# Second layer's mixer and attention kept in feature rows: statistics by matmul with ones, roots spread by matmul, norms and gates folded into weights

## What was changed

The d and e stages are written anew so that less goes over token rows.

- The mixer's modulation (times 1 + ca, plus sa) is done by ScalarE as it takes the transposed tiles out of PSUM, and a second pass of ScalarE writes the squares. Before, GpSimd did it in token rows.
- Sums of squares are taken by TensorE, with the squares as the stationary operand and one column of ones as the moving one. The root comes back as one value per token and is spread over all partitions by matmuls of its column, broadcast, with the identity.
- The first layer norm of the attention is not applied to rows: its weights, its bias and the subtraction of the mean are folded into the weights (QWC, QWB), and the root is applied to the product (e_qv). The second is folded into the router's weights in the same way (RTC, RTB); the normalised rows are still made for the experts.
- The gate ga is folded into the projection's weights (PJG) and into a diagonal matrix (DGA), so that the projection comes out in token rows with x1 added.
- The folded weights are made once, ahead of the stages of layer 1, and the scheduler's table and graph are changed to fit.

```diff
+        def qkv_weight():
+            return TW[:, T_Q0:T_Q0 + 2, :].rearrange("p a b -> p (a b)")[:, 0:QKV]
...
-        B_ORDER = ("c_w c_x "
-                   "d_ve d_rs d_xn d_ht d_ve2 d_rs2 d_nt d_tp d_nf d_x1 d_tp2 d_x1t d_ve3 d_rs3 d_n2t d_tp3 d_n2 d_fc d_g d_pj d_u d_bk d_x "
-                   "e_ve e_rs e_xn e_mod e_ve2 e_rs2 e_n1 e_tp e_l1 e_qk e_qv e_dd e_e e_ao e_at e_aot e_pj e_h1 e_rs3 e_n2 e_tp2 "
-                   "e_l2 e_lg e_top e_cn e_rk e_oh e_tab e_tac").split()
+        C_ORDER = "c_w c_x d_ve d_rs d_xn d_tp d_hq d_hf".split()
+        D_ORDER = "d_ms d_ve2 d_rs2 d_bc d_nf d_x1 d_xq d_ms3 d_ve3 d_rs3 d_bc3 d_n2 d_fc d_g d_pj d_x e_ve e_rs e_xn e_tp e_hf e_hq".split()
+        E_ORDER = "e_ms e_ve2 e_rs2 e_qv e_dd e_e e_ao e_at e_aot e_pj e_h1 e_ve3 e_rs3".split()
+        R_ORDER = "e_top e_cn e_rk e_oh e_tab e_tac".split()
...
+            for m, name in enumerate(C_ORDER):
+                task(name, c, (C_ORDER[m - 1], c) if m else None)
+            for m, name in enumerate(D_ORDER):
+                task(name, c, (D_ORDER[m - 1], c) if m else ("d_hq", c))
+            needs["d_nf", c].append(("d_hf", c))
+            needs["d_xq", c].append(("d_hf", c))
+            task("e_mod", c, ("e_xn", c))
+            for m, name in enumerate(E_ORDER):
+                task(name, c, (E_ORDER[m - 1], c) if m else ("e_hq", c))
+            task("e_qk", c, ("e_ms", c))
+            needs["e_qv", c].append(("e_qk", c))
+            needs["e_h1", c].append(("e_mod", c))
+            task("e_tp2", c, ("e_h1", c))
+            task("e_l2", c, ("e_tp2", c))
+            task("e_lg", c, ("e_l2", c))
+            task("e_n2", c, ("e_rs3", c))
+            for m, name in enumerate(R_ORDER):
+                task(name, c, (R_ORDER[m - 1], c) if m else ("e_lg", c))
+            needs["e_top", c].append(("e_rs3", c))
...
-            def rms(c, dst, src, rs, done):
-
-                act.wait_ge(rs.of[c], rs.nth)
-                for n, t in enumerate(tiles(c)):
-                    last = nc.scalar.activation(dst(n), src(n), ACT.Copy, scale=RS[:, t:t + 1])
-                last.then_inc(done.of[c], 1)
+            def st_d_hq(c):
+                b = c // CPB
+                act.wait_ge(d_tp.of[c], d_tp.nth)
+                nc.scalar.activation(SQ[c % 2], PS[:, by(c), :], ACT.Square, scale=MF[:, 1, CA, b:b + 1],
+                                     bias=MF[:, 1, SA, b:b + 1]).then_inc(d_hq.of[c], 1)
+
+            def st_d_hf(c):
+                b = c // CPB
+                evacuate(d_tp, d_hf, c, hc(c), by(c), MF[:, 1, CA, b:b + 1], MF[:, 1, SA, b:b + 1])
+
+            def st_d_xq(c):
+                act.wait_ge(d_x1, c + 1)
+                act.wait_ge(d_ms.of[c], d_ms.nth)
+                nc.scalar.activation(SQ[c % 2], X1[c % 2], ACT.Square).then_inc(d_xq.of[c], 1)
+
+            def st_e_hf(c):
+                b = c // CPB
+                evacuate(e_tp, e_hf, c, hc(c), by(c), MF[:, 1, CB, b:b + 1], SBC[:, b:b + 1])
+
+            def st_e_hq(c):
+                b = c // CPB
+                nc.scalar.activation(SQ[c % 2], PS[:, by(c), :], ACT.Square, scale=MF[:, 1, CB, b:b + 1],
+                                     bias=SBC[:, b:b + 1]).then_inc(e_hq.of[c], 1)
...
-            def st_e_l1(c):
-                evacuate(e_tp, e_l1, c, hc(c), bx(c), COL[:, L1W:L1W + 1], COL[:, L1B:L1B + 1])
-
-            def st_e_qv(c):
-                for n in range(TPC // 2):
-                    act.wait_ge(e_qk, (TPC // 2) * c + n + 1)
-                    t = TPC * c + 2 * n
-                    nc.scalar.activation(QV[:, t:t + 2, :], PS[:, by(c) - n, 0:2 * QKV].rearrange("p (t n) -> p t n", t=2),
-                                         ACT.Copy).then_inc(e_qv, 1)
...
+                evacuate(e_tp2, e_l2, c, hc(c), by(c), 1.0)
...
+                mm(2, ON[:, :], QWC[:, :], cols=slice(0, QKV))
+                mm(2, ON[:, :], RTC[:, :], cols=slice(QKV, QKV + NE))
+                mm(2, ON[:, :], MF[:, 1, SBT, :], cols=slice(QKV + NE, QKV + NE + B))
+                mm(3, COL[:, L1B:L1B + 1].to_broadcast([P, P]), qkv_weight(), cols=slice(0, QKV))
+                mm(3, COL[:, L2B:L2B + 1].to_broadcast([P, P]), RT[:, :], cols=slice(QKV, QKV + NE))
...
             def st_d_tp(c):
-                pe.wait_ge(d_nt.of[c], d_nt.nth)
-                turn_tiles(bx(c), lambda n: HT[:, TPC * c + n, :])
+                pe.wait_ge(d_xn.of[c], d_xn.nth)
                 turn_tiles(by(c), lambda n: xn(c, n)).then_inc(d_tp.of[c], 1)
-            def st_d_tp2(c):
-                pe.wait_ge(d_x1, c + 1)
-                turn_tiles(bx(c), lambda n: X1[c % 2][:, n * P:(n + 1) * P]).then_inc(d_tp2.of[c], 1)
-
-            def st_d_tp3(c):
-                pe.wait_ge(d_n2t.of[c], d_n2t.nth)
-                turn_tiles(by(c), lambda n: xn(c, n)).then_inc(d_tp3.of[c], 1)
+            def sums(src, bank, c, at=0):
+
+                for n in range(TPC):
+                    last = mm(bank, src[:, n * P:(n + 1) * P], ON[:, 0:1], cols=slice(at + n, at + n + 1))
+                return last
+
+            def st_d_ms(c):
+                pe.wait_ge(d_hq.of[c], d_hq.nth)
+                sums(SQ[c % 2], bx(c), c).then_inc(d_ms.of[c], 1)
+
+            def st_d_ms3(c):
+                pe.wait_ge(d_xq.of[c], d_xq.nth)
+                sums(SQ[c % 2], by(c), c).then_inc(d_ms3.of[c], 1)
+
+            def spread(rs, bank, done, c):
+
+                pe.wait_ge(rs.of[c], rs.nth)
+                for n, t in enumerate(tiles(c)):
+                    last = mm(bank, RS[:, t:t + 1].to_broadcast([P, P]), ID[:, :], cols=slice(n * P, (n + 1) * P))
+                last.then_inc(done.of[c], 1)
...
             def st_d_pj(c):
-                for j in range(NF):
-                    pe.wait_ge(d_g, NF * c + j + 1)
-                    last = mm(bx(c), TW[:, T_P0 + j, :], G1[c % 2][:, j, :], start=(j == 0), stop=(j == NF - 1))
+                b = c // CPB
+                pe.wait_ge(d_g, NF * (c + 1))
+                for n in range(TPC):
+                    at = slice(n * P, (n + 1) * P)
+                    mm(bx(c), X1[c % 2][:, at], DGA[:, b, :], stop=False, cols=at)
+                    for j in range(NF):
+                        last = mm(bx(c), G1[c % 2][:, j, at], PJG[:, b, j, :], start=False, stop=(j == NF - 1), cols=at)
                 last.then_inc(d_pj.of[c], 1)
-            def st_d_bk(c):
-                pe.wait_ge(d_u, c + 1)
-                turn_tiles(by(c), lambda n: U2[c % 2][:, n * P:(n + 1) * P]).then_inc(d_bk.of[c], 1)
-
             def st_e_tp(c):
-                pe.wait_ge(e_n1.of[c], e_n1.nth)
-                turn_tiles(bx(c), lambda n: xn(c, n)).then_inc(e_tp.of[c], 1)
+                pe.wait_ge(e_xn.of[c], e_xn.nth)
+                turn_tiles(by(c), lambda n: xn(c, n)).then_inc(e_tp.of[c], 1)
+
+            def st_e_ms(c):
+                pe.wait_ge(e_hq.of[c], e_hq.nth)
+                sums(hc(c), bx(c), c)
+                sums(SQ[c % 2], bx(c), c, TPC).then_inc(e_ms.of[c], 1)
             def st_e_qk(c):
-                pe.wait_ge(e_l1.of[c], e_l1.nth)
                 for n in range(TPC // 2):
+                    if n:
+                        pe.wait_ge(e_ve2.of[c], e_ve2.nth)
                     for m in range(2):
                         i = 2 * n + m
-                        last = mm(by(c) - n, hc(c)[:, i * P:(i + 1) * P], TW[:, T_Q0:T_Q0 + 2, :].rearrange("p a b -> p (a b)")[:, 0:QKV],
-                                  cols=slice(m * QKV, (m + 1) * QKV))
+                        last = mm(by(c) - n, hc(c)[:, i * P:(i + 1) * P], QWC[:, :], cols=slice(m * QKV, (m + 1) * QKV))
                     last.then_inc(e_qk, 1)
...
             def st_e_tp2(c):
-                pe.wait_ge(e_n2.of[c], e_n2.nth)
-                turn_tiles(by(c), lambda n: NX[:, TPC * c + n, :]).then_inc(e_tp2.of[c], 1)
+                pe.wait_ge(e_h1, c + 1)
+                turn_tiles(by(c), lambda n: HT[:, TPC * c + n, :]).then_inc(e_tp2.of[c], 1)
...
+            def st_mod_w(_):
+
+                dve.wait_ge(tw2_done, 1)
+                dve.wait_ge(small_in, 16 * 18)
+                V.tensor_scalar(QWC[:, :], qkv_weight(), COL[:, L1W:L1W + 1], None, ALU.mult)
+                V.tensor_scalar(RTC[:, :], RT[:, :], COL[:, L2W:L2W + 1], None, ALU.mult).then_inc(modw, 1)
...
+                V.scalar_tensor_tensor(QWC[:, :], PS[:, 2, 0:QKV], -1.0 / D, QWC[:, :], ALU.mult, ALU.add)
+                V.scalar_tensor_tensor(RTC[:, :], PS[:, 2, QKV:QKV + NE], -1.0 / D, RTC[:, :], ALU.mult, ALU.add)
+                V.scalar_tensor_tensor(SBC[:, :], PS[:, 2, QKV + NE:QKV + NE + B], -1.0 / D, MF[:, 1, SBT, :], ALU.mult, ALU.add)
+                V.tensor_copy(QWB[:, :], PS[:, 3, 0:QKV])
+                V.tensor_copy(RTB[:, :], PS[:, 3, QKV:QKV + NE])
...
+                for b in range(B):
+                    for j in range(NF):
```

(111 more changed lines are left out.)

41 lines of the change are left out of this document (18 added, 23 removed).

## The program it belongs to

```python
# mixer of layer 1, on h = ln(x) * (1 + ca) + sa
normed = rmsnorm(h) * input_norm_w
hs = scan(a, normed)                      # h_t = a * h_(t-1) + normed_t, along the sequence
x1 = h + hs * c_out + normed * d_skip
n2 = rmsnorm(x1) * ff_norm_w
x = x + ga * (x1 + silu(n2 @ fc_w.T) @ proj_w.T)

# attention and experts of layer 1, on h = ln(x) * (1 + cb) + sb
q, k, v = split(layer_norm(h, ln1_w, ln1_b) @ qkv_w.T)   # 16 heads of 8, 4 groups of k and v
h1 = h + attention(q, k, v) @ proj_weight.T               # the sequence axis has 2 entries: the batch
y = layer_norm(h1, ln2_w, ln2_b)
logits = y @ router_weight                                # 8 experts, top 2, with a capacity
x = x + gb * (h1 + experts(y, top_2(softmax(logits))))
```

## Baseline

| what | us |
|---|---|
| median of three runs | 533.7 |
| lowest and highest | 530.39, 535.83 |
| profiled execution's own time | 535.99 |
| its span | 534.0 |
| PE busy | 386.2 (72%) |
| DVE busy | 286.1 (54%) |
| POOL busy | 238.3 (45%) |
| ACT busy | 198.8 (37%) |

### Profiler output for the unedited kernel

One profiled execution on the slowest core, in us unless ns is written; L12 is line 12 of the kernel. 1 busy time (PEld: TensorE's weight loads), 2 busy tenths in 40 slices (PEclk: granted clock), 3 DMA queues, 4 the chain that ended last, 5 costly groups with the idle time before them and its releaser, 6 DMA issues.

```text
span 534.0 us, 7806 instructions
## 1 busy us (share of the span) xinstructions
PE 386.2 (72%) x2248; PEld 311.5 (58%) x2248; DVE 286.1 (54%) x1162; ACT 198.8 (37%) x520; POOL 238.3 (45%) x242
## 2 busy tenths in 40 slices
PE   2569889889999999837899754269878553787500
PEld 2325647667888976737788644247667452576400
DVE  5996573572137571237555487975585847211112
ACT  1023331127865542325756402048743010344200
POOL 3022210025255202787566387275873056654072
PEclk9999957699999999996999956559987675588755
DMA  4462412064467844252867111137642024368422
GB/s 123 124 218 87 130 43 61 1 208 141 122 188 213 236 136 147 82 185 71 242 199 199 53 48 46 22 100 167 182 118 91 0 68 143 91 193 212 136 54 64
DMA packets 54157, 66.00 MB, mean 124 GB/s; under 512 B 9143, under 2 KB 38308, under 8 KB 54116
## 3 DMA queue, kind: packets, MB, share of 16 engines
q1 hardware_dynamic: 49124, 55.28, 33.8%
q0 software_dynamic: 4992, 10.23, 8.9%
HBM read 56.32 MB, written 15.47 MB: 134 GB/s over the span
## 4 chain that ended last, share of the span: by engine, by line
PE 47%; DVE 20%; POOL 13%; DMA 8%; issue 7%; ACT 3%; SPq 0%; POOLq 0%; ACTq 0%; DVEq 0%
PE PS L971 42%; POOL YG L739 7%; DMA RF<-tokens,XIX 5%; PE PS L976 3%; POOL RF L739 3%; POOL RS L689 2%; DVE PA L1564 2%; PE PS L1166 2%; DVE XN L1314 2%; DMA outs<-RF 1%; DVE ST L1295 1%; DMA YG<-outs,YIX 1%; DVE YG L1681 1%; DVE PB L1567 1%; DMA COL<-in_L_attn_a_log_dram 1%
## 5 line engine op out<-in xcount | busy, mean ns | idle before, releaser
L739 POOL DMA_INDIRECT RF<-tokens,XIX x92 | 91.8, 998 | 124.2 <-PE PS L1166 65.6
L971 PE MATMUL PS<-RF,RE 128*128 128x128 f32 x552 | 88.0, 300 | 7.7 <-ACT RF L863 3.3
L739 POOL DMA_INDIRECT YG<-outs,YIX x64 | 62.6, 979 | 58.3 <-DMA outs<-RF 40.6
L971 PE MATMUL PS<-RE 128*128 128x128 f32 x552 | 84.5, 292 | 4.4 <-DVE RF L1674 3.2
L971 PEld LDWEIGHTS PS<-RF,RE 128*128 128x128 f32 x552 | 76.9, 209 | 18.2 <-issue 6.4
L971 PEld LDWEIGHTS PS<-RE 128*128 128x128 f32 x552 | 74.8, 204 | 11.2 <-issue 8.4
L1674 DVE COPY RF<-PS 128x128 f32<-128x128 f32 x92 | 26.6, 289 | 86.9 <-PE PS L971 84.6
L689 POOL TENSOR_TENSOR RS<-VE,MH 128x4 f32<-128x4 f32 x32 | 33.1, 1034 | 76.8 <-DVE VE L1306 75.4
L878 ACT ACTIVATE RE<-PS,B1B 128x128 f32<-128x128 f32 x184 | 52.3, 373 | 7.8 <-PE PS L971 7.7
L1166 PE MATMUL PS<-ID,RF 128*128 128x128 f32 x92 | 29.0, 315 | 25.1 <-DMA RF<-tokens,XIX 23.9
L971 PE MATMUL PS<-PB,PA 128*64 128x128 f32 x128 | 25.1, 379 | 22.8 <-DVE PB L1567 22.8
(11 more groups left out here) (272 smaller groups left out, 691.7 us busy)
## 6 DMA issues: line engine op xcount, KB each, us to landing
RE<-weights SPq DMA_DIRECT2D x46, 512.0 KB, 4.8
RE<-weights SPq DMA_DIRECT2D x46, 256.0 KB, 3.2
outs<-RF SPq DMA_DIRECT2D x44, 128.0 KB, 3.7
weights<-in_L_ffn_We_dram SPq DMA_DIRECT2D x1, 2048.0 KB
weights<-in_L_ffn_We_dram SPq DMA_DIRECT2D x8, 256.0 KB
RF<-tokens,XIX POOLq DMA_INDIRECT x92, 3.6
X<-in_L_attn_x3d_dram SPq DMA_DIRECT2D x4, 256.0 KB, 3.2
weights<-in_L_ffn_moe_w_dram SPq DMA_DIRECT2D x1, 1024.0 KB
```

Source lines behind the costliest of these rows:

```text
L739: nc.gpsimd.indirect_dma_start(out=dst, out_offset=None, in_=src, in_offset=bass.IndirectOffsetOnAxis(ap=index, axis=0)).then_inc(sem, 16)
L971: return nc.tensor.matmul(PS[0:rows, bank, cols], lhsT, rhs, start=start, stop=stop)
```

## A guess before measuring

TensorE was taken to bound the kernel from 270 to 302 us, later the serial chain of chunks 2 and 3. A chain 13 to 14 us shorter, with 3 us gained against 3 to 4 lost, gave 519 us, range 506 to 532.

## Measured

Slower: a run takes 2.1% more time than it did.

| | us |
|---|---|
| changed kernel, median of 4 runs | 541.6 (538.61 to 546.38) |
| kernel before on the same chip, median of 4 runs | 532.05 (529.67 to 535.83) |
| ratio, changed to before | 1.0207, 95% interval 1.0152 to 1.0263 |
| profiled execution of the changed kernel, own time and span | 546.38, 544.3 |

The account below looks back on a forecast made before the run.

Parts of the forecast that it names:

- what the added matmuls cost at the end: Per chunk, small matmuls at 0.30 us each, about 9 us of TensorE, nearly all on the chain.
- the full stretch: From 270 to 302 us, TensorE busy 30.9 of 32 us; some 4 us more work per early chunk, 3 to 4 lost.
- The price of a removed transpose: Per chunk, four groups of four transposes go, at 0.30 us each, taking 4.8 us off the chain.
- each chunk's serial chain of norm, scan, attention and router: Per chunk, 22 to 23 us removed against about 9 us of added TensorE work: net 13 to 14 us less.
- The step of the chain: From 420 to 447 us, chains of chunks 2 and 3 set the last expert blocks' start; savings carry nearly fully to the end.
- The step of the full stretch: From 302 to 350 us, earlier routing of chunks 0 and 1 saves perhaps 3 us, against 3 to 4 us of TensorE.
- The other side: Small matmuls queue behind expert matmuls, delaying the full stretch by 8 us; new order makes chain wait: 539 us, slower 0.08.

## Afterwards

### Why the prediction was wrong

The main cause of the slowdown is the added TensorE work: small matmuls that sum, spread and project in float32, about 0.31 us each whether they have one moving column or 128. With 64 of them left out (48 of the 64 one-column sums and the 16 products that add x1), so that TensorE was busy 387.0 us as in the kernel before (386.2), the kernel took 527.0 us and was 1.1% faster than before; with them it took 541.6 us, 2.1% slower. In a second order of the same instructions the same cut gave 521.9 against 533.9 us. Part of what the cut saves is the chain through these matmuls, part is the room they take from the expert blocks; the runs don't separate the two. A second cost stands beside it. With the 16 gathers left out that bring back the experts' results of layer 1 for chunks 0 and 1, and all TensorE work kept, the kernel took 529.9 us. The kernel before does these gathers too, and what it would gain without them was not tried, so their share of the slowdown stays open.

Point by point:

- **A step that failed, and the one behind the main cause: what the added matmuls cost at the end.** Their price on TensorE was right. The prediction put the added small matmuls at 0.30 us each, about 9 us of TensorE per chunk, and counted them on one chunk's chain and with 3 to 4 us in the full stretch. The added groups took 39.6 us for four chunks, 9.9 us per chunk, once the 7.5 us of the 512-column projection they replace are taken off (24.7 us before, 17.2 after in that group). But leaving out 16 of these matmuls per chunk, which by those terms is worth about 9 us (an estimate: 16 times 0.30 us on one chain, and some 4 us in the full stretch), saved 12 to 16 us.
- **The price of a removed transpose was wrong.** It was put at 0.30 us, the mean length of a transpose's record. Such records overlap: the 48 transposes of that group covered 8.4 us, 0.18 us each. From 236 to 446 us the transposes of these stages covered 23.8 us before and 11.6 after, with 64 fewer: 3.1 us less per chunk and not 4.8. TensorE's busy time grew by 22.3 us, 5.6 us per chunk, where the prediction set some 4 us against the full stretch.
- **The chain did get shorter, by less.** The prediction took 13 to 14 us off each chunk's serial chain of norm, scan, attention and router. From the first gather for layer 1's expert blocks to the moment when the last group's slots in those blocks are known, the changed kernel took 88.7 us in its profiled execution and 85.9 in another trace of the same order, not 97.1: 8.4 to 11.2 us less. With the TensorE work cut it took 82.6, 14.5 us less. Part of the loss is that the two chunks of a group now reach their routing together. Their top-two steps are 6 us apart in place of 22, and the second chunk waits for the first one's table: TensorE builds it (PB) ahead of the matmuls that rank the second chunk's tokens (CSO):

```profile
433.27 3.68 PE L1004 MATMUL PS<-PB,PA 128*64 128x128 f32 x16 [6.58 <-DVE PB L1650]
436.87 0.64 PE L1004 MATMUL PS<-CSO,UT 128*128 128x32 f32 x2
```

  In the timeline of VectorE the changed kernel takes 15.8 us from the second top-two (MAX8) to its one-hots (PB):

```profile
422.28 0.37 DVE L1584 MAX8 M<-LOG 128x8 f32<-128x8 f32 x4
...
428.47 0.37 DVE L1584 MAX8 M<-LOG 128x8 f32<-128x8 f32 x4
...
431.99 1.22 DVE L1650 TENSOR_TENSOR PB<-IOB,SLO 128x1024 f32<-128x1024 f32 x1
444.31 1.22 DVE L1650 TENSOR_TENSOR PB<-IOB,SLO 128x1024 f32<-128x1024 f32 x1
447.84 0.24 DVE L1706 TENSOR_SCALAR SEL<-ROW,TOK 128x23 f32<-128x23 f32 x1
```

  The kernel before takes 10.6 us for it:

```profile
410.84 0.39 DVE L1501 MAX8 M<-PS 128x8 f32<-128x8 f32 x4 [2.59 <-PE PS L971]
...
420.92 1.21 DVE L1567 TENSOR_TENSOR PB<-IOB,SLO 128x1024 f32<-128x1024 f32 x1
432.47 0.39 DVE L1501 MAX8 M<-PS 128x8 f32<-128x8 f32 x4 [1.19 <-PE PS L971]
...
443.10 1.21 DVE L1567 TENSOR_TENSOR PB<-IOB,SLO 128x1024 f32<-128x1024 f32 x1
446.68 0.24 DVE L1623 TENSOR_SCALAR SEL<-ROW,TOK 128x23 f32<-128x23 f32 x1
```

- **The step of the chain that failed: "a microsecond off one chunk's chain is nearly one off the end", since "later nothing is full".** The wait for the last routing had not been idle: GpSimd fetched the results of the third group of expert blocks (layer 1, chunks 0 and 1) in it. In the changed kernel these 16 gathers, 1.26 us from one to the next, moved between the last group's block gathers, and the stretch from the last group's slots to the transpose of its last block took 61.0 us in place of 51.2. The 8.4 us gained were given back there. With the gathers left out the stretch took 54.1 us, and with the third group's blocks moved ahead 51.1 us (43.9 in the kernel before with the same change of order).
- **The step of the full stretch that failed: the stretch up to layer 1's first gather "shrinks by perhaps 3 us", against 3 to 4 us of TensorE.** Counted from the first adding of expert results, it took 129.7 us in place of 123.2 (127.0 in another execution of the same order), so it grew by 3.8 to 6.5 us. The slots came within 1.5 us of where they had come before. From them to the gather it took 5.3 us more, for the rows for the experts and the gated inputs that the scheduler had put behind the routing. What this wait costs at the end stays open: an order without it, made by two added dependences, brought the slots 11.1 us later. The cut of TensorE's work takes 4.5 to 7.2 us off this stretch.
- **The other side was named, and its mechanism was close.** The prediction's strongest way to a slower kernel was that small matmuls queue behind expert matmuls, while the new order lets the chain wait elsewhere, with 539 us; it gave slower a chance of 0.08. Measured were 541.6 us. What it had not said is that the added matmuls cost outside the full stretch too, 3.3 to 6.1 us from the first gather to the last slots. The sum was made for one chunk's chain, yet where TensorE is busy 31 of 32 us the shorter stages of other engines are worth little: with the TensorE work cut, the stretch to layer 1's first gather took 122.5 us, 0.7 us less than before the change.
- **The order explains the profile, not the difference.** Giving the third group's blocks priority took the changed kernel from 541.6 to 535.6 us and the kernel before from 531.5 to 526.1 us. Taking work off VectorE, ScalarE and GpSimd at about equal TensorE busy time was worth 1.1% (527.0 us) in the order as dealt, less than half of the 14 us forecast for the change with all its TensorE work.

### What to carry to other kernels

Moving work from row engines to TensorE pays by the matmul and its weight load, not by the columns: a sum over partitions with one column cost 0.31 us here, as much as a full product, and 64 small matmuls, some 20 us of busy time, were worth 12 to 16 us at the end. Before a chain is shortened, look at what other engines do during it; results that were fetched in its shadow will need another place (here 16 gathers, and a last stretch 9.8 us longer). Where a scheduler deals the order, compare the two orders at a few cuts of the trace, and put the same new priority into the kernel before as a control: here it gained as much there.

### What the runs showed of the hardware

- VectorE's normalisation of the experts' rows (HB, 128 x 128 float32 from SBUF) took 345 ns in the kernel before and 594 ns in the changed one, mean of 16. In the changed one a set of four of them took 3.20 us and the set of four after it (XN) 3.13 us while GpSimd worked on its gated inputs (353.01 to 358.81 us); the set of HB just ahead, at 351.78 us, took 1.10 us. The Trainium skill, "SBUF — State Buffer", section "SBUF: two separate sides", says that VectorE in a two-port mode and GpSimd take a shared port pair as an exclusive lock, so that the second one fully waits. The trace agrees that one is held up, by some 2 us a set: the longest of the 16 took 1422 ns, about as long as one of GpSimd's instructions there (1.26 to 1.40 us). Which mode VectorE was in no run here shows.
- The granted clock of TensorE differs between executions of the same instructions: from 75 to 102 us, with code and order the same, it was 0.63 in one execution and 0.87 in another, between the two levels of 1.2 and 2.4 GHz as a mean of the stretch, and the first adding came at 229.4 and at 221.6 us. Such a shift is nearly as large as the effect of the change, so stretches of two kernels are compared here from that first adding on.
- The busy time of the same 2466 records was 408.5 us in one execution of the changed kernel and 390.9 us in another order with a mean granted clock of 0.85 in place of 0.83: busy time on TensorE is no fixed measure of its work.
